# A transformer layer over 64 graphs: finer pieces in a new order on all engines, and f32r dummy products on a tile of ones

**Trace summary.** One profiled execution on the slowest core, in us unless ns is written; L12 is line 12 of the kernel. 1 busy time (PEld: TensorE's weight loads), 2 busy tenths in 40 slices (PEclk: granted clock), 3 DMA queues, 4 the chain that ended last, 5 costly groups with the idle time before them and its releaser, 6 DMA issues.

```text
span 104.6 us, 2712 instructions; the slowest of 8 cores (103.0 to 104.6 us)
## 1 busy us (share of the span) xinstructions
PE 96.7 (93%) x902; PEld 89.9 (86%) x902; DVE 78.5 (75%) x287; ACT 72.6 (69%) x238; POOL 53.7 (51%) x66
## 2 busy tenths in 40 slices
PE   4999999999889999677999999999999999999990
PEld 4958989969769999457998899998999999999990
DVE  0388489999898999899799999967456976373511
ACT  3435549999999999899999237767812685776300
POOL 3118059979997996966909697710005840000000
PEclk9996799999999999999999999999999999999998
DMA  2799998000003341426952245950300000002202
GB/s 64 207 289 230 318 253 291 17 3 0 0 6 154 107 132 60 161 119 145 228 116 96 108 161 122 200 123 2 103 6 0 0 0 0 6 0 100 79 21 100
DMA packets 8659, 10.80 MB, mean 103 GB/s; under 512 B 963, under 2 KB 7750, under 8 KB 8646
## 3 DMA queue, kind: packets, MB, share of 16 engines
q1 hardware_dynamic: 8230, 10.24, 33.8%
q10 hardware_dynamic: 416, 0.39, 1.1%
HBM read 6.96 MB, written 3.67 MB: 102 GB/s over the span
## 4 chain that ended last, share of the span: by engine, by line
PE 67%; ACT 22%; DMA 3%; issue 2%; DVE 2%; POOL 1%; DVEq 0%; POOLq 0%
PE bank L1099 22%; PE bank L1118 22%; ACT pw L498 15%; PE bank L1063 5%; PE bank L964 4%; DMA xs<-in_x 3%; PE bank L970 2%; PE bank L1053 2%; PE bank L928 2%; ACT nt_sb L467 2%; PE bank L1075 2%; ACT pT L506 1%; ACT q_sb L491 1%; ACT k_sb L485 1%; PE bank L1020 1%
## 5 line engine op out<-in xcount | busy, mean ns | idle before, releaser
L498 ACT ACTIVATE pw<-pw,min_z 128x128 f32<-128x128 f32 x64 | 25.0, 410 | 1.2 <-DVE min_z L689 1.2
L769 DVE TENSOR_TENSOR h_lo<-h_sb,h_hi 128x256 fp32r<-128x256 f32 x32 | 15.2, 489 | 6.0 <-ACT h_sb L535 5.9
L1099 PE MATMUL bank<-n_hi,mlp_hi 128*128 128x256 f32 x64 | 18.5, 289 | 1.4 <-issue 1.4
L1118 PE MATMUL bank<-mlp_hi,h_hi 128*128 128x256 f32 x64 | 18.6, 291 | 0.0
L1118 PE MATMUL bank<-mlp_lo,h_hi 128*128 128x256 f32 x64 | 18.1, 283 | 0.0
L1099 PE MATMUL bank<-n_hi,mlp_lo 128*128 128x256 f32 x64 | 18.1, 283 | 0.0
L1099 PE MATMUL bank<-n_lo,mlp_hi 128*128 128x256 f32 x64 | 18.1, 283 | 0.0
L1118 PE MATMUL bank<-mlp_hi,h_lo 128*128 128x256 f32 x64 | 18.1, 283 | 0.0
L357 POOL TENSOR_TENSOR pw<-pw,rinv 128x512 f32<-128x512 f32 x16 | 17.4, 1100 | 0.9 <-DVE rinv L697 0.8
L689 DVE CUSTOM_DVE_ANT_0 pw<-bank,mask_add 128x128 f32<-128x128 f32 x64 | 14.5, 282 | 0.2
L1099 PEld LDWEIGHTS bank<-n_hi,mlp_hi 128*128 128x128 f32 x64 | 12.3, 192 | 2.0 <-issue 1.9
(11 more groups left out here) (89 smaller groups left out, 229.3 us busy)
## 6 DMA issues: line engine op xcount, KB each, us to landing
exchange<-blocks SPq DMA_DIRECT2D x5, 512.0 KB, 3.3
pT<-exchange SPq DMA_DIRECT2D x20, 128.0 KB, 4.6
mlp_raw<-in_w SPq DMA_DIRECT2D x2, 1024.0 KB, 11.1
xs<-in_x SPq DMA_DIRECT2D x3, 256.0 KB, 6.7
out<-xs SPq DMA_DIRECT2D x3, 256.0 KB, 2.2
qkv_raw<-in_wk ACTq DMA_DIRECT2D x1, 256.0 KB, 3.2
qkv_raw<-in_wq SPq DMA_DIRECT2D x1, 256.0 KB, 4.5
qkv_raw<-in_wv SPq DMA_DIRECT2D x1, 256.0 KB, 5.1
```

The source lines that it names most:

```text
L498: nc.scalar.activation(pw[:, u, h, :], pw[:, u, h, :], ACT.Exp, bias=min_z[:, u, h:h + 1], scale=-1.0, accum_out=sums[:, u, h:h + 1]).then ...
L769: nc.vector.tensor_tensor(h_lo[:, n % HB, :], h_sb[:, n % 2, :], h_hi[:, n % HB, :].bitcast(FP32), ALU.subtract).then_inc(h_lo_done, 1)
L1099: mm = nc.tensor.matmul(up_ps(i, f), a[:, k, outs], b[:, i % 2, k, :], start=(n == 0), stop=(n == len(terms) - 1))
L1118: mm = nc.tensor.matmul(y_ps(i, j), a[:, n % HB, toks], b[:, f, :], start=(f == 0 and u == 0 and (j == 0 or i == PAIRS - 1)), stop=(f == F ...
```

**Timings so far.**

- time, median of 3 runs (range): 106.89 us (106.61 to 106.90)
- the profiled execution: its time, its span: 106.34 us, 104.6 us
- spans of the 8 cores: 103.0 to 104.6 us
- TensorE products, weight loads: 96.7 us (93%), 89.9 us (86%)
- VectorE: 78.5 us (75%)
- ScalarE: 72.6 us (69%)
- GpSimd: 53.7 us (51%)
- chain of waits that ended last: TensorE 67%, ScalarE 22%, DMA 3%, no visible cause 2%, VectorE 2%

**Computes.**

```python
# x: (64, 128, 256) f32, adj: (64, 128, 128) bool; 8 heads of 32, feed-forward width 1024
nx = layernorm(x, ln1_g, ln1_b)
q, k, v = (nx @ W + b, split in heads, for W, b of Wq, Wk, Wv)
scores = einsum('bqhd,bkhd->bhqk', q, k) / sqrt(32)
scores = where(adj, scores, -1e9)
out = einsum('bhqk,bkhd->bqhd', softmax(scores), v)
x = x + out @ Wo + bo
nx = layernorm(x, ln2_g, ln2_b)
return x + gelu(nx @ W1 + b1, exact) @ W2 + b2
```

**Patch.** The queues of TensorE, VectorE, ScalarE and GpSimd are written anew. Work on a pair of graphs is cut into one piece per graph or per half of the hidden width (`row_stats`, `row_norm`, `upper_half`, `keys`, `queries`, `values`, `out_projection`, `norm_2`, `weight_blocks`, and `split_2` into `upper_2` and `lower_2`), with semaphore counts to match, and the pieces stand in another order. The dummy products multiply a tile of ones, f32r, 128x256, in portions of 12, 5, 5 and 3: from the start, after the first rows of x have landed, after the first variances, and behind the first spreading of the bias rows. The second spreading of a bias row moves behind three upper products. The sizes of the real products and their number do not change; each of the five block transposes on VectorE becomes two of half the size.

```diff
-    WARM = (10, 1, 2)
+    WARM = (12, 5, 5, 3)
...
+        warm = sb("warm", [P, T2], F32R)
...
-        warm_ps = bank[5][:, 0:P]
+        warm_ps = bank[5][:, 0:T2]
...
-                sp.wait_ge(blocks_done, n + 1)
+                sp.wait_ge(blocks_done, 2 * n + 2)
...
+            nc.gpsimd.memset(warm[:, :].bitcast(FP32), 1.0).then_inc(warm_done, 1)
...
             weights_lo(Q, slice(1, 2))
+            inv_std(1)
             masks(0)
-            inv_std(1)
+            masks(1)
             weights_lo(V, slice(0, 2))
+            add_out_bias(0)
             lower_half(1)
+            masks(2)
             inv_std(2)
-            add_out_bias(0)
             normalise(0, 0)
-            masks(1)
+            mlp_lower(0)
             normalise(0, 1)
-            inv_std(3)
             lower_half(2)
             normalise(1, 0)
             normalise(1, 1)
-            masks(2)
-            add_out_bias(1)
+            inv_std(3)
+            mlp_lower(1)
             normalise(2, 0)
             normalise(2, 1)
-            mlp_lower(0)
+            mlp_lower(2)
+            masks(3)
...
             bias_rows_out(0)
             bias_rows_out(1)
             keys_out(0, [0])
             keys_out(0, [1])
-            weights_hi(V)
-            transposed_out(1)
+            transposed_out(1, [0])
+            transposed_out(1, [1])
             exps(0, 0, 1)
-            exps(0, 1, 8)
-            keys_out(1)
-            exps(1, 0, 2)
-            exps(1, 2, 4)
-            queries_out(1)
-            transposed_out(2)
+            exps(0, 1, 2)
+            exps(0, 2, 3)
+            exps(0, 3, 4)
+            exps(0, 4, 5)
+            keys_out(1, [0])
+            exps(0, 5, 6)
+            exps(0, 6, 7)
+            keys_out(1, [1])
+            exps(0, 7, 8)
+            exps(1, 0, 1)
+            queries_out(1, [0])
+            exps(1, 1, 2)
+            exps(1, 2, 3)
+            transposed_out(2, [0])
...
-            exps(4, 6, 8)
-            keys_out(3)
-            exps(5, 0, 3)
+            exps(4, 5, 6)
+            exps(4, 6, 7)
+            exps(4, 7, 8)
+            exps(5, 0, 1)
+            queries_out(3, [0])
+            exps(5, 1, 2)
+            exps(5, 2, 3)
+            keys_out(3, [0])
+            keys_out(3, [1])
+            queries_out(3, [1])
             exps(5, 3, 4)
-            queries_out(3)
             exps(5, 4, 5)
-            exps(5, 5, 8)
+            exps(5, 5, 6)
+            exps(5, 6, 7)
+            exps(5, 7, 8)
+            n2_out(0)
             exps(6, 0, 1)
             exps(6, 1, 2)
+            exps(6, 2, 3)
             heads_out(1)
-            n2_out(0)
-            exps(6, 2, 8)
...
-                dve.wait_ge(p_done, 2 * g + 2)
-                n = by_dma.index(g)
+            def weight_blocks(g, k):
+                dve.wait_ge(p_done, 2 * g + k + 1)
+                n, hs = by_dma.index(g), slice(HPT * k, HPT * k + HPT)
                 if n > 1:
                     dve.wait_ge(blocks_out[by_dma[n - 2]], 16)
-                nc.vector.transpose(blocks[:, n % 2, :].rearrange("p (j h q) -> p h j q", j=QB, h=HEADS),
-                                    pw[:, g % NB, :, :].rearrange("p h (j k) -> p h j k", j=QB))\
+                turned = blocks[:, n % 2, :].rearrange("p (j h q) -> p h j q", j=QB, h=HEADS)
+                nc.vector.transpose(turned[:, hs, :, :],
+                                    pw[:, g % NB, hs, :].rearrange("p h (j k) -> p h j k", j=QB))\
                     .then_inc(blocks_done, 1)
 
...
-                                                   rstd2[:, g:g + 1], ALU.subtract, ALU.mult)
-                last.then_inc(nx2_done, 1)
-
-            def split_2(i):
+                nc.vector.tensor_scalar(nx2[:, i % 2, j, :], xs[:, g, :], mv2[:, g, 0:1],
+                                        rstd2[:, g:g + 1], ALU.subtract, ALU.mult).then_inc(nx2_done, 1)
+
+            def upper_2(i):
                 dve.wait_ge(n2_done, KT * (i + 1))
                 if i > 1:
                     dve.wait_ge(up_mm, FT // 2 * (i - 1))
                 nc.vector.tensor_copy(n2_hi[:, i % 2, :, :], n2_sb[:, :, :]).then_inc(n2_hi_done, 1)
+
+            def lower_2(i):
                 dve.wait_ge(n2_hi_done, i + 1)
...
-            pair_norm(0)
+            row_norm(0)
+            row_norm(1)
             weights_lo(K, 0)
             weights_lo(K, 1)
-            first_halves()
-            pair_stats(1)
+            first_upper()
+            weights_lo(Q, 0)
+            row_stats(2)
+            row_stats(3)
             variances(1)
+            first_transposed_out()
             first_lower(0)
             first_lower(1)
-            weights_lo(Q, 0)
-            pair_norm(1)
+            row_norm(2)
+            row_norm(3)
             first_query_out(0)
-            pair_stats(2)
+            row_stats(4)
+            row_stats(5)
             first_query_out(1)
-            upper_half(1)
+            variances(2)
+            upper_half(1, [0])
+            upper_half(1, [1])
             scores_out(0, 0)
-            variances(2)
             scores_out(0, 1)
+            mlp_upper(0)
+            mlp_upper(1)
+            mlp_upper(2)
+            row_norm(4)
             reciprocals(0, 0)
             scores_out(1, 0)
-            mlp_upper(0)
-            pair_stats(3)
+            row_norm(5)
+            values_out(0)
             reciprocals(0, 1)
-            pair_norm(2)
-            values_out(0)
-            variances(3)
             scores_out(1, 1)
-            mlp_upper(1)
-            upper_half(2)
+            row_stats(6)
+            row_stats(7)
+            mlp_upper(3)
+            upper_half(2, [0])
+            upper_half(2, [1])
+            values_out(1)
             reciprocals(1, 0)
-            values_out(1)
             scores_out(2, 0)
             weights_out(0)
             reciprocals(1, 1)
-            mlp_upper(2)
+            variances(3)
             scores_out(2, 1)
-            pair_norm(3)
+            mlp_upper(4)
+            reciprocals(2, 0)
+            mlp_upper(5)
+            mlp_upper(6)
+            weights_out(1)
             scores_out(3, 0)
-            reciprocals(2, 0)
...
+            scores_out(5, 1)
             reciprocals(4, 1)
-            variances_2(0)
-            scores_out(5, 1)
-            weights_out(3)
-            weight_blocks(4)
             norm_2(0)
+            weight_blocks(4, 0)
+            norm_2(1)
+            weight_blocks(4, 1)
             reciprocals(5, 0)
-            values_out(3)
-            reciprocals(5, 1)
             scores_out(6, 0)
             scores_out(6, 1)
-            weight_blocks(5)
+            reciprocals(5, 1)
+            upper_2(0)
+            weight_blocks(5, 0)
+            lower_2(0)
+            weight_blocks(5, 1)
+            values_out(3)
             scores_out(7, 0)
-            split_2(0)
-            mlp_upper(4)
-            reciprocals(6, 0)
             scores_out(7, 1)
...
                 for _ in range(times):
-                    nc.tensor.matmul(warm_ps, ident[:, :], ident[:, :], start=True, stop=True)
-
-            def spread_biases():
+                    nc.tensor.matmul(warm_ps, warm[:, 0:P], warm[:, :], start=True, stop=True)
+
+            def spread_biases(n):
                 pe.wait_ge(ones_done, 1)
                 pe.wait_ge(bias_in, 48)
-                nc.tensor.matmul(bank[2][:, :], ones_one[:, :], bias_one[:, 0:2, :], start=True, stop=True)\
+                dst, rows = ((bank[2][:, :], slice(0, 2)), (bank[3][:, 0:H], slice(2, 3)))[n]
...
-                for b in range(2):
-                    for k in range(KT):
-                        mm = nc.tensor.matmul(wo_ps[:, b, :], oT[:, b, k, :], wo_sb[:, k, :],
-                                              start=(k == 0), stop=(k == KT - 1))
-                mm.then_inc(wo_mm, 1)
+                for k in range(KT):
+                    mm = nc.tensor.matmul(wo_ps[:, b, :], oT[:, b, k, :], wo_sb[:, k, :],
+                                          start=(k == 0), stop=(k == KT - 1))
+                if b == 1:
+                    mm.then_inc(wo_mm, 1)
 
...
+            pe.wait_ge(warm_done, 1)
             warm_up(WARM[0])
             pe.wait_ge(x_in[0], 16)
             warm_up(WARM[1])
+            pe.wait_ge(var_done, 1)
+            warm_up(WARM[2])
+            pe.wait_ge(consts, 1)
             transposed(0)
-            spread_biases()
-            warm_up(WARM[2])
+            spread_biases(0)
+            warm_up(WARM[3])
             project_upper(K, k_ps(0, 0), 0, 0)
             project_upper(K, k_ps(0, 1), 0, 1)
+            project_upper(Q, q_ps(0, 0), 0, 0)
+            spread_biases(1)
             project_lower(K, k_ps(0, 0), 0, 0)
             project_lower(K, k_ps(0, 1), 0, 1)
-            project_upper(Q, q_ps(0, 0), 0, 0)
             project_lower(Q, q_ps(0, 0), 0, 0)
             project_upper(Q, q_ps(0, 1), 0, 1)
```

(246 more changed lines are left out.)

93 lines of the change are left out of this document (42 added, 51 removed).

**Forecast.** It saw TensorE bounding the start to about 15 us, ScalarE's exponentials from 20 to 44 us, then TensorE to the end; only idle time and slow clock could be won. 106.9 - 0.7 - 1.1 + 0.6 = 105.7 us, range 103.9 to 107.4.

**After the run.** The edit saved 0.71% of the run time.

The changed kernel took 105.88 us (median of 11 runs, 105.25 to 106.17) against 106.61 us for the kernel before beside it. The ratio is 0.9929, 95% interval 0.9905 to 0.9952: 0.7% faster. A ratio here leaves out runs in which one half of the chip lagged at a lower clock or that were over 1.5% above the fastest of their kernel; in the experiments these are, among others, three of the six with the dummies alone (107.9 to 108.0 us) and two of the six with the spreading put back (107.1 and 107.2).

A forecast was written before the change was run, and what follows sets the result against it.

The forecast's parts named there:

- 0.7 us won at the start: Chain before 12 us: about 1.2 us from the clock and 0.5 from shorter dummies, less roughly 0.7 on VectorE.
- 1.1 us won ahead of the MLP: First MLP product, 47.66 us after 1.36 us of TensorE idleness: the first pair's earlier second layer norm wins 1.1 us.
- 0.6 us lost to casts that VectorE meets early: Three W1 casts behind the first graph's scores can block VectorE until 16 to 18 us; with moved MLP-weight work, 0.6 lost.
- the new dummy products to keep TensorE's clock up (1.2 us): TensorE's start: if the dummies keep the clock up, twelve products of the chain before 12 us save about 1.2 us.
- a shorter portion of them ahead of the keys (0.5): TensorE's start: a shorter dummy portion in front of the chain's products, once 1.05 us, saves about 0.5 us.
- 0.7 for VectorE's later lower halves: VectorE at the start: two statistics, a weight split and the variances go before the lower halves, handing back roughly 0.7 us.

**Why the prediction was right in its direction and too large in its size.**

The prediction was 105.7 us, 1.2 us less than the 106.9 us it started from, from three terms: 0.7 us won at the start, 1.1 us won ahead of the MLP, 0.6 us lost to casts that VectorE meets early. The kernel took 105.88 us, 0.73 us less than the 106.61 us of the kernel before beside it. The direction was right; of the terms only the middle one had the right mechanism. That 105.7 lies so near 105.88 is in part luck: its base was 0.3 us too high.

**What the gain is.** From the first MLP product on TensorE hardly pauses in either kernel: it was busy for 54.16 of 54.34 us before and for 54.10 of 54.45 us after. So the change is worth about what it moves that product: from 47.66 to 47.15 us, 0.5 us, on the cores that set the time, those whose granted clock falls to half near 8.4 us (the other cores: 0.6 us); 0.4 us of it is left at the end. It moves because the second layer norm of the first pair of graphs is split before it is needed (done at 45.65 us; before, begun at 46.87 and done at 47.56), which closes 1.36 us of idleness. This was the prediction's main reason, and it holds. With the layer norm put back late in the changed kernel, and the two pieces of GpSimd that it would then meet cut to almost nothing, TensorE stood 1.6 us there again and the gain was gone: cores without a fall ended at 103.3 to 104.0 us, against 102.6 to 103.3 in the changed kernel and 103.0 to 103.7 before.

**Why it is less than the 1.1 us counted.** ScalarE takes the layer norm's operand out ahead of the attention output instead of behind it. That piece takes 0.90 us, and the attention output came 1.15 us later after the change: 0.25 us from the later start, 0.90 us from the swap. The output projection waits for it. From that projection's start to the first MLP product it was 3.32 us and is 1.62, so 1.7 won, 0.9 given back, and with a few hundredths lost on the way 0.76 net. The prediction had priced the gap and left out what the swap costs on ScalarE, the engine that ran all the time there; its 1.1 us was too large by a third.

**The start won nothing: the step that failed.** The prediction counted on the new dummy products to keep TensorE's clock up (1.2 us) and on a shorter portion of them ahead of the keys (0.5), less 0.7 for VectorE's later lower halves; these make 1.0, of which it took 0.7. The f32r dummies did not hold the clock: in the profiled runs two of eight cores fell to a granted clock of 0.50 near 8.4 us before and two after, though after the change TensorE had been busy from 1.1 us on but for 0.5 us. With the dummies alone put into the kernel before two fell as well, near 9.3 us, and the time did not change (ratio 0.999, 0.9959 to 1.0021, from three runs). The key products did start 0.7 us earlier. But the second spreading of a bias row now lies among them, on the cores with a fall at the lower clock, 0.83 us instead of 0.43, and the first scores started 0.2 us later than before (14.04 against 13.81). Put back beside the first spreading, it gave 0.4 us back in the trace of such a core (scores at 13.65 us), but too little to be told in the time (0.9919, 0.9889 to 0.995, against 0.9929). VectorE's later lower halves, to which 0.7 us of loss had been given, were ready at 10.5 us and did not hold the slowest cores, which came to them at 11.97. They did hold cores without a fall: with the spreading put back the first product that needs them followed their subtraction by the same 0.48 us on all seven, and the first scores came no earlier than before (12.32 to 13.13 us, before 12.32 to 12.96). The Trainium skill, "TensorE: Matmul & The Clock Gate", Part 1, has the lower clock as the default, which activity releases. It adds that the gate's rhythm does not start with the kernel; that cores under one program differ fits this. No run here varied what stood between 6 and 8.4 us enough to show what would hold it.

**The casts cost nothing: the second step that failed.** W1 had landed when VectorE came to it (casts at 17.25 us, no wait before them). The second graph's scores were taken out 1.7 us later, and ScalarE did not wait for them, since it had the first graph's exponentials and the next pair's keys to do meanwhile; its waits for VectorE's minima up to 47 us even went from 1.2 to 0.7 us. From its first exponential to the attention output ScalarE needed 27.97 us before and 28.87 after, and the swapped piece alone makes that 0.90. The two wrong terms, 0.7 won and 0.6 lost, nearly cancelled; that is why the sum came close, and it was luck.

**What the prediction did not see, and what decides.** The early layer norm put alone into the kernel before made it 2.2% slower (1.0174 to 1.0257), and the changed kernel with that part put back late was 2.1% slower than the kernel before (1.0176 to 1.0242). Both put VectorE's split of the layer norm beside GpSimd's lower halves of the MLP weights. The cast then took 0.96 or 0.66 us instead of 0.42, the subtraction 1.64 instead of 0.69. VectorE's queue was late, TensorE stood up to 1.9 us in the first and 2.8 us in the second, and behind these pauses the clock fell to 0.50 on two and three of the eight cores. In the first that cost nothing to be seen (105.9 us with a fall only there, 105.3 to 105.9 without any), in the second 1.4 us. With the two colliding pieces on GpSimd cut from 512 columns to 8 (VectorE zeroes their place at the start), the two kernels came to 1.0023 (0.9999 to 1.0047) and 0.9966 (0.993 to 1.0002). In the changed kernel the cast begins while GpSimd is idle (0.43 us), and the subtraction only meets the end of one normalisation (0.90 us).

The collision is not all. With it cut away, the early layer norm alone brought the first MLP product 1.2 us forward on the cores with a fall, more than the whole change does, and still won nothing. TensorE then waited 0.4 to 1.6 us, on all eight cores, for the transposed weights of the third pair, and 0.6 us for VectorE's copy of the first MLP sums: the split had gone ahead of the block transpose whose result comes back through DRAM. The changed kernel has the product that needs these weights two pieces further back and does not wait. So the early layer norm makes the gain only within the new order: the split where GpSimd nearly leaves VectorE alone, and work enough on TensorE ahead of the transposed weights. That this place in the queue, and the block transposes cut in two around the split, are what keeps the gain is read from the traces; neither was tried alone. The Trainium skill, "SBUF — State Buffer", section "SBUF: two separate sides", says that GpSimd shares one pair of ports with VectorE under an exclusive lock; that a VectorE instruction takes it in a mode with two ports, or with two inputs in SBUF against a GpSimd one that reads SBUF; and that the loser blocks for the other's whole instruction. The rows agree for the subtraction, which has two inputs in SBUF: beside the early split GpSimd's second lower half ended at 46.33 us and the subtraction at 46.88, 0.55 us later; in the changed kernel the normalisation ended at 45.10 and the subtraction at 45.65, again 0.55.

**What stays open.** The cores whose clock falls differ from run to run, and the time goes with it. Runs in which the clock of any core fell average 106.52 us before (25 runs, those beside the later experiments) and 105.95 after (7), those in which none fell 105.83 (2) and 105.45 (4). Like against like the change is thus worth 0.4 to 0.6 us, which fits the traces. The rest of the 0.73 us may come from fewer runs with a fall, 7 of 11 against 25 of 27; the numbers are too small to settle it, and what sets how many cores fall stays open. So does what the finer pieces alone give. The changed kernel stands close to the wait for the transposed weights: with the spreading put back two of its cores waited 0.4 and 0.9 us for them.

**What to carry to other kernels.**

Price a gap by what closes it: a piece moved ahead on a full engine delays all that it overtakes, here by 0.90 of 1.7 us. Before moving a cast or a subtraction on VectorE from SBUF to SBUF, look at what GpSimd does in that stretch; one collision cost more (0.95 us on a piece of 0.69) than the whole change was worth. And look at what comes next on the engine that is freed: it reached the transposed weights before they were there. Small pieces on TensorE belong where its clock is high or where it would wait anyway, not among products that run at the lower clock.

**What the runs showed of the hardware that was not expected.**

- A subtraction 128x512 on VectorE took 0.69 us alone and 1.64 us beside GpSimd's, and the cast in front of it 0.42 and up to 0.96 us. A block transpose did not mind: 1.24 us beside GpSimd's subtractions in the kernel before, and 1.24 with GpSimd idle.
- Pauses of TensorE of 1.36 and 1.6 us were followed by no fall of the clock on any core. Pauses of 1.9 and 2.8 us were, on two and three of eight cores: with the layer norm late again, core 7 ran at 0.50 from 49.4 us to 52.5, and core 0 of the same run stayed at 1.00.
- The fall near 8.4 us cost its core about 1 us, and some core of the eight had a lowered mean clock in half of the runs or more of every kernel here, with fp32 dummies on an identity and with f32r ones on ones alike.
